# TensorE's address table read by half rounds of 16 slots, the next half's words loaded ahead

### Which function is being tuned?

```python
x, src, dst = _rec_inputs()          # src random, dst sorted, denser at low nodes
...
msg = h[src_l] * norm[:, None]
agg = jax.ops.segment_sum(msg, dst_l, num_segments=n)
...
x = _layernorm(x + _L0_gnn_ref(x, edge_index, ...), axis=-1)
x = _layernorm(x + _L1_gnn_ref(x, edge_index, ...), axis=-1)   # two convolutions
x = _layernorm(x + _L2_gnn_ref(x, edge_index, ...), axis=-1)   # four GRU steps
x = _layernorm(x + _L3_gnn_ref(x, ..., edge_index), axis=-1)   # two convolutions
```

### Which lines change?

The words of the table lie by half rounds: 2 words of window progress and 16 places, at a distance of 20 words. TensorE's sequencer loads 18 words per half round. Inside a group the words of the next half are loaded ahead of the current half's products; the group's first half is loaded at the start of the group, and in the last loop both halves of a round are loaded at the start of the round. The small products and VectorE's copy write the new layout, and the tiles behind TABW move by 256 bytes.

```diff
@@ -34,7 +34,8 @@
 NQ = -(-NWIN // QW)
 RING = 3
 PLACE = 128
-TW = SR + RB
+HS = 2 * SB
+TW, TP = HS + 2, HS + 4
 MAXSLOT = NWIN * (EC + 1)
 MAXROUND = MAXSLOT // SR + 1
 HALF = 0.5
@@ -137,19 +138,19 @@
-        TABW = at(24992, 4 * GB * TW, I32, 1)
-        ENDR = at(27296, NQ, I32, 1)
+        TABW = at(24992, 4 * 2 * GB * TP, I32, 1)
+        ENDR = at(27552, NQ, I32, 1)
...
@@ -565,8 +566,9 @@
                 dve.wait_ge(S["tables_mm"], g + 1)
                 dve.tensor_copy(W5O, ps[6][:, 0:2])
                 dve.tensor_scalar(IDX, ps[6][:, 2:4], SBASE, float(EC), ALU.add, ALU.min).then_inc(S["idx_ready"], 1)
-                dve.tensor_copy(TABW[:, bass.ds((g & 3) * (GB * TW), GB * TW)],
-                                ps[6][0:1, 8:8 + GB * TW]).then_inc(S["tables_read"], 1)
+                dve.tensor_copy(TABW[:, bass.ds((g & 3) * (2 * GB * TP), 2 * GB * TP)].rearrange(
+                                    "p (h s) -> p h s", s=TP)[:, :, 0:TW],
+                                ps[6][0:1, 8:8 + 2 * GB * TW].rearrange("p (h s) -> p h s", s=TW)).then_inc(S["tables_read"], 1)
                 dve.wait_ge(S["tables_read"], g + 1)
                 dve.tensor_scalar(MSK, IOW[:, 0:P], W5O[:, 1:2], None, ALU.is_ge).then_inc(S["key_step"], 1)
                 dve.tensor_scalar(SBASE, SBASE, float(GS), None, ALU.add)
@@ -908,13 +910,13 @@
                 for t in range(WT):
                     pe.matmul(ps[6][:, 0:4], CMP[:, t, :], DLT[:, t, :], start=t == 0, stop=t == WT - 1,
                               skip_group_check=True)
-                rows = ps[6][0:1, 8:8 + GB * TW].rearrange("p (r s) -> p r s", s=TW)
+                rows = ps[6][0:1, 8:8 + 2 * GB * TW].rearrange("p (h s) -> p h s", s=TW)
                 for t in range(WT):
-                    pe.matmul(rows[:, :, RB:TW], ADW[:, t:t + 1], CMP[:, t, :].rearrange("p (r s) -> p r s", s=SR),
+                    pe.matmul(rows[:, :, 2:TW], ADW[:, t:t + 1], CMP[:, t, :].rearrange("p (h s) -> p h s", s=HS),
                               start=t == 0, stop=t == WT - 1, skip_group_check=True)
                 for t in range(WT):
-                    i = pe.matmul(rows[:, :, 0:RB], QDW[:, t:t + 1],
-                                  CMP[:, t, SB - 1:GS:SB].rearrange("p (r s) -> p r s", s=RB),
+                    i = pe.matmul(rows[:, :, 0:2], QDW[:, t:t + 1],
+                                  CMP[:, t, SB - 1:GS:SB].rearrange("p (h s) -> p h s", s=2),
                                   start=t == 0, stop=t == WT - 1, skip_group_check=True)
                 i.then_inc(S["tables_mm"], 1)
 
@@ -944,24 +946,28 @@
             pe.sem_inc(S["slots_done"], SR)
             turn_keys(0)
 
-            rounds_made = [0]
-
-            def add_up(turn):
-
-                table = [pe.alloc_register(f"pe_table{rounds_made[0]}_{j}") for j in range(TW)]
-                pairs = [pe.alloc_register(f"pe_pairs{rounds_made[0]}_{j}") for j in range(RB)]
-                rounds_made[0] += 1
-                pe.load(table[0:TW - SB], TABW[0:1, bass.ds((turn & (4 * GB - 1)) * TW, TW - SB)])
-                for r in range(RB):
-                    if r == RB - 1:
-                        pe.load(table[TW - SB:TW], TABW[0:1, bass.ds((turn & (4 * GB - 1)) * TW + TW - SB, SB)])
-                    to = [places[:, bass.ds(pe.snap(table[RB + r * SB + i], donate=True, min_val=0,
+            halves_made = [0]
+
+            def table_of(turn, h):
+
+                table = [pe.alloc_register(f"pe_table{halves_made[0]}_{j}") for j in range(TW)]
+                halves_made[0] += 1
+                pe.load(table, TABW[0:1, bass.ds((turn & (4 * GB - 1)) * (2 * TP) + h * TP, TW)])
+                return table
+
+            def add_up(turn, h, table):
+
+                pairs = [pe.alloc_register(f"pe_pairs{halves_made[0]}_{j}") for j in range(2)]
+                halves_made[0] += 1
+                for k in range(2):
+                    r = 2 * h + k
+                    to = [places[:, bass.ds(pe.snap(table[2 + k * SB + i], donate=True, min_val=0,
                                                     max_val=4 * PLACE * (QW * RING - 1), guaranteed_mod_val=0,
                                                     out_of_modulus=4), 4 * WC)].bitcast(F32) for i in range(SB)]
                     for ap in to:
                         pe.lower_ap(ap)
-                    pe.reg_alu(pairs[r], table[r], 1, ALU.max)
-                    begun = pe.snap(pairs[r], min_val=1, max_val=NQ)
+                    pe.reg_alu(pairs[k], table[k], 1, ALU.max)
+                    begun = pe.snap(pairs[k], min_val=1, max_val=NQ)
                     pe.wait_ge(S["hot_ready"], turn * RB + r + 1)
                     pe.wait_ge(S["zeroed"], begun)
                     for i in range(SB):
@@ -972,15 +978,20 @@
             groups = pe.value_load(NRD[0:1, 1:2], min_val=EC // GS, max_val=MAXROUND // GB)
             with pe.Fori(0, groups) as g:
                 pe.wait_ge(S["tables_read"], g + 1)
-                add_up(g * GB)
-                tables(g + 1)
-                add_up(g * GB + 1)
-                add_up(g * GB + 2)
-                turn_keys(g + 1)
-                add_up(g * GB + 3)
+                now = table_of(g * GB, 0)
+                for h in range(2 * GB):
+                    after = table_of(g * GB + (h + 1) // 2, (h + 1) % 2) if h + 1 < 2 * GB else None
+                    add_up(g * GB + h // 2, h % 2, now)
+                    now = after
+                    if h == 1:
+                        tables(g + 1)
+                    if h == 5:
+                        turn_keys(g + 1)
             with pe.Fori(0, pe.snap(rounds - groups * GB, min_val=1, max_val=GB)) as i:
                 pe.wait_ge(S["tables_read"], groups + 1)
-                add_up(groups * GB + i)
+                first, second = table_of(groups * GB + i, 0), table_of(groups * GB + i, 1)
+                add_up(groups * GB + i, 0, first)
+                add_up(groups * GB + i, 1, second)
 
 
 
```

More of the change, by code:

```diff
@@ L139, in build @@
         KR = at(23956, 2 * 2 * GS, F16, P)
-        TABW = at(24992, 4 * GB * TW, I32, 1)
-        ENDR = at(27296, NQ, I32, 1)
[L142 to L152, removed]
+        TABW = at(24992, 4 * 2 * GB * TP, I32, 1)
+        ENDR = at(27552, NQ, I32, 1)
+        DLT = at(27868, WT * 4, F16, WP).rearrange("p (t k) -> p t k", k=4)
+        ADW = at(27908, 6, F16, WP)
+        QDW = at(27920, 6, F16, WP)
+        W5O = at(27932, 2)
+        IDX = at(27940, 2, I32)
+        SBASE = at(27948, 1)
+        ZR = at(27952, 1)
+        NRD = at(27956, 4, I32, 1)
+        PRE = at(27972, WT, F32, WP)
+        PCOL = at(27992, 1)
+        ZZ = at(27996, 128, F16)
         WCT = pre(0, 12 * D)
```

### What does the profiler show before the change?

The page is one execution under the profiler, slowest core; times in us unless marked ns, Lnnn a source line. Parts: engine busy times, 40 slices in busy tenths (PEclk is TensorE's granted clock), DMA queues, the critical chain, the costliest instruction groups (busy, mean ns, idle before and its releaser), DMA issues.

```text
span 1098.5 us, 15251 instructions
## 1 busy us (share of the span) xinstructions
PE 947.0 (86%) x5501; PEld 572.1 (52%) x5502; DVE 577.0 (53%) x1403; ACT 297.3 (27%) x412; POOL 37.0 (3%) x47
## 2 busy tenths in 40 slices
PE   5565555555699999999999999999999999899994
PEld 4455445444356557556545544554565455456552
DVE  7699989775547523257433232331332456534376
ACT  1114668998100011111122211211221334200000
POOL 2011210110000000000000000000000000000000
PEclk9566775555799999999999999999999999999997
DMA  4100000000000000000100000000000000000001
GB/s 112 38 10 9 14 14 10 9 9 0 10 21 27 22 1 1 8 20 26 30 1 1 1 15 1 1 1 15 1 1 24 10 20 15 13 1 1 13 23 31
DMA packets 21339, 15.82 MB, mean 14 GB/s; under 512 B 1511, under 2 KB 20384, under 8 KB 21288
## 3 DMA queue, kind: packets, MB, share of 16 engines
q1 hardware_dynamic: 20104, 12.49, 4.1%
q0 software_dynamic: 1184, 2.62, 0.9%
HBM read 10.96 MB, written 3.99 MB: 14 GB/s over the span
## 4 chain that ended last, share of the span: by engine, by line
PE 77%; DVE 10%; issue 5%; ACT 4%; DMA 4%; POOL 0%; ACTq 0%; DVEq 0%; POOLq 0%; SPq 0%
PE windows L1011 53%; PE windows L968 4%; DVE arena L637 4%; PE windows L1032 4%; PE windows L1033 4%; PE windows L1040 2%; ACT counts L1124 2%; PE windows L1034 2%; PE windows L1035 2%; DMA arena<-in_edges,arena 2%; PE bank L1068 1%; ACT windows L1130 1%; PE bank L1058 1%; PE windows L1043 1%; DMA arena<-counts 1%
## 5 line engine op out<-in xcount | busy, mean ns | idle before, releaser
L1011 PE MATMUL windows<-counts,arena 125*128 125x500 f16 (+1 forms) x3150 | 611.7, 352 | 2.8 <-DVE arena L730 2.8
L1011 PEld LDWEIGHTS windows<-counts,arena 125*128 125x128 f16 x3150 | 306.0, 97 | 282.5 <-issue 4.5
L968 PE MATMUL windows<-arena 125*128 125x125 f16 x1088 | 113.1, 283 | 86.9 <-DVE arena L637 56.1
L637 DVE TENSOR_TENSOR arena<-arena 125x2000 f16<-125x2000 f16 x136 | 155.9, 1196 | 27.2 <-PE windows L968 25.5
L968 PEld LDWEIGHTS windows<-arena 125*128 125x128 f16 x1088 | 96.9, 129 | 102.8 <-DVE arena L637 86.4
L1124 ACT ACTIVATE counts<-windows 126x1000 f32 (+1 forms) x78 | 79.1, 1014 | 74.5 <-PE windows L968 74.4
L729 DVE TENSOR_SCALAR arena<-bank 125x512 f16<-125x512 f32 (+1 forms) x21 | 13.3, 634 | 155.7 <-PE bank L1058 155.7
L1130 ACT ACTIVATE windows<-arena 128x1000 f32<-128x1000 f32 x76 | 76.5, 1007 | 2.4
L1181 ACT ACTIVATE arena<-bank 128x500 f32<-128x500 f32 (+1 forms) x42 | 22.6, 538 | 149.2 <-PE bank L1068 149.2
L1174 ACT ACTIVATE arena<-windows 128x500 f32<-128x500 f32 (+1 forms) x35 | 18.8, 537 | 155.8 <-PE windows L1035 129.3
L707 DVE SCALAR_TENSOR_TENSOR arena<-windows,arena 128x500 f32<-128x500 f32 (+1 forms) x21 | 13.9, 663 | 81.7 <-PE windows L1040 56.1
(11 more groups left out here) (248 smaller groups left out, 754.8 us busy)
## 6 DMA issues: line engine op xcount, KB each, us to landing
arena<-in_x SPq DMA_DIRECT2D x1, 1562.5 KB
arena<-in_x SPq DMA_DIRECT2D x4, 250.0 KB
x<-arena SPq DMA_DIRECT2D x4, 250.0 KB
arena<-x SPq DMA_DIRECT2D x4, 250.0 KB
out<-arena SPq DMA_DIRECT2D x4, 250.0 KB
gate_weights<-counts SPq DMA_DIRECT2D x1, 768.0 KB, 3.6
arena<-gate_weights SPq DMA_DIRECT2D x4, 192.0 KB
arena<-in_whht SPq DMA_DIRECT2D x4, 192.0 KB
```

The source lines that it names most:

```text
L637: dve.tensor_tensor(LM[:, r, :, 0:P, :], IO2.rearrange("p (a n) k -> p a n k", a=1).broadcast_to([P, SB, P, 2]), key.rearrange("p (j a k) ...
L968: pe.matmul(to[i], LM[:, r, i // 2, :, i % 2], LM[:, r, SB // 2 + i // 2, 0:WC, i % 2], start=False, stop=False, skip_group_check=True).th ...
L1011: i = pe.matmul(agg, part[:, k, :], AT[:, k, o_:o_ + m], start=k == 0 and q == 0, stop=k == NC - 1 and q == len(pin) - 1)
```

### How fast was the old version?

| what | value |
| --- | --- |
| time, median of 3 runs | 1100.3 us (1099.66 to 1100.72) |
| the profiled execution's own time | 1100.29 us |
| its span in the profile | 1098.5 us |
| TensorE busy | 947.0 us (86%) |
| VectorE busy | 577.0 us (53%) |
| ScalarE busy | 297.3 us (27%) |
| products of the build, L968 | 113.1 us busy, 1088 products |
| one-hot factors, L637 | 155.9 us busy, 136 instructions of 1196 ns |
| windows kept, L1124, and cleared, L1130 | 79.1 and 76.5 us busy |

### Did it help?

The kernel now needs 0.7% more time.

The changed kernel takes 1108.78 us (median of 4 runs, 1106.85 to 1108.91), the kernel before 1100.29 us beside it. The ratio is 1.007, with a 95% interval of 1.0055 to 1.0085: 8.5 us slower.

What follows compares the result with a forecast made beforehand. Inside the build loop VectorE bounds from 84 to 173 us, ScalarE from 173 to 273 us, with TensorE about 55% busy. Forecast: 1100.3 - 0.4 - 1.0 - 0.3 + 0.3 = 1098.9 us, range 1096.6 to 1101.0 us.

Steps and rivals of the forecast that it cites:

- about 1 us of a read can hide behind the products before it: At a round's start, products start 1.89 to 2.33 us after the product before; about 1 us of the read can hide.
- this pair in the last loop alone: Last loop reads both halves before its first product; its 2.33 us gap stays or grows by some 0.3 us.
- the same 36 words: Per round the same 36 words are read, in reads of 18 rather than 28 and 8.
- The gain of 1.0 us for ScalarE: ScalarE's keep at 179.99 us waited 1.19 us for products; about 1.0 us of that goes.
- 0.3 us later: Other waits of ScalarE on TensorE, after it becomes the limit, give perhaps 0.3 us.
- VectorE's term: From 84 to 173 us VectorE waits at most 1.4 us on TensorE, of which 0.4 is counted as gained.
- VectorE and ScalarE set the pace of the two stretches: VectorE busy 80.14 of 89 us from 84 to 173 us; ScalarE 94.02 of 100 us from 173 to 273.
- The strongest way to slower: Each half's read stalls mid-round; about 1 us in some rounds reaches ScalarE and tail: 1103 us; slower by over 0.2%: 0.12.
- Its 1103 us: Kernel time forecast if mid-round read stalls of about 1 us in some rounds reach ScalarE and the tail.

### Why was the prediction wrong?

The main cause of the measured 8.5 us is this: the change makes TensorE's sequencer do two table reads of 1.59 us in a row in front of a group's first products, and of each round's products in the last loop, and no new product begins meanwhile. The gap there grew to 3.7 to 3.8 us in the later half of the build (before: one read of 1.87 us, a gap of 2.2 to 2.3 us at the same places). Behind it ScalarE, which bounds the later half of the build, stood still for 1.2 to 2.3 us each time. With each half read directly before its own products, and the reads as many and as long, the kernel took 1101.14 us (ratio to before 1.0002); with only the first two reads of each group put side by side again it took 1109.06 us. So a loss of this size is taken away and brought back by the pair alone. The parts do not simply add up: with the other halves of a group read ahead as well, that kernel took 1106.42 us, and with the pairs of the last loop besides, which is the changed kernel, 1108.78. The pair also needs its long reads: at 20 words a read (1.36 us) and with every pair in place the kernel took 1100.51 us.

Point by point:

- The forecast said that about 1 us of a read can hide behind the products before it, once the words are loaded ahead. This step failed. A read takes place in the sequencer's own line of work, so "ahead" only means that it stands before the current half's products instead of behind them. Between two halves inside a group TensorE mostly stands still for 0.8 to 1.0 us in either order, ahead or in its own turn (112 to 138 us of both traces). The kernel before already hid its read of 8 words (592 ns): it began at 144.4 us, while 32 products ran in one piece from 143.30 to 146.82 us. Reading ahead did win something in one case only, 2.6 us, where two reads stood in a row at the group's start already (1109.06 to 1106.42 us), and with reads of 18 words it never made the kernel faster than own turns did. A group's first read has nothing to stand ahead of, and there the order puts a second one beside it. The forecast had seen this pair in the last loop alone, and priced it at 0.3 us; the gap grew from 2.33 to 3.81 us, by 1.48, in the last of two such rounds, and putting the last loop back ended the build 2.2 us sooner. It had overlooked the same pair at the start of each of eight groups.
- It took the reads of a round as the same 36 words and so as about the same time. They grew from 2466 to 3184 ns. A read of 18 words takes 1592 ns, one of 20 words 1361. By themselves the 718 ns a round cost about 2.5 us: with a read at the start and one in the middle of each round the kernel took 1098.64 us at 2468 ns a round and 1101.14 us at 3184. Against the kernel before that is no clear loss, as the cut into halves had won 1.8 us first. In the pair they weigh more: two reads of 1.36 us in a row left gaps of 3.25 us, and that kernel took 1100.51 us; it won time in the early part, and still lost some at each late group's start.
- The gain of 1.0 us for ScalarE, where it becomes the limit, and of 0.3 us later did not come. Its waits for TensorE in that stretch rose from 3.6 to 8.5 us, the last copy aside.
- VectorE's term was counted as 0.4 us gained of 1.4. Its waits for TensorE in the first stretch rose to 7.6 us, yet the stretch lost only 0.8 us, since its waits for the gather's DMA (6.9 us before) went away. The pair is not what raised them: with each half read in its own turn they are 7.0 us. That VectorE and ScalarE set the pace of the two stretches was right, and so was their order.
- The strongest way to slower named the right nature of a read, that it holds the sequencer, and the wrong place: the middle of a round. The kernel before with its reads cut at 20 and 16 words has a gap of 0.37 us there and took 1098.64 us. Its 1103 us was too low.
- Of the 8.5 us, 1.7 arise behind the build, together with a lower granted clock at the start of the layers (0.50 in place of 0.79) and at one later place (0.91 in place of 1.00). The same part was as long with each half read in its own turn (812.9 us, the kernel of 1101.14 us), and as short as before with the pair at each group's start (810.8 us, the kernel of 1109.06 us). So it does not follow the table reads. Why the clock differs between executions stays open.

### What carries over to other kernels?

Loading registers ahead pays only if the load runs beside something; look at how long the sequencer's own instructions take and whether they follow each other, since the busy rows leave them out and the profile may put a gap down to the engine whose signal came last. Here 3.71 us were put down to ScalarE, and two reads of TensorE's sequencer filled 3.2 us of them. When a loop is turned into one that works one step ahead, look at its first turn: that is where two steps' preparation stands together, and a short loop has many first turns. A producer with 45% of idle time can still set the end, if its idle time comes in one gap that is longer than what its consumer has in hand.

### What did the runs show of the hardware?

- A register load from SBUF by TensorE's sequencer took 592 ns for 8 words (the kernel before), 1106 for 16 and 1361 for 20 (the kernels with these cuts), 1874 for 28 (before): 79 ns and about 256 ns for each four words. Words left over cost nearly as much as a whole four, each: 18 words took 1592 ns (the changed kernel) and 30 took 2367. A load of 6 words that began off a multiple of 16 bytes took 1467 ns. That the fetches go by aligned fours is read out of these durations; nothing in the trace names it. The Trainium skill, "DMA: Bandwidth & Descriptors", Latency and other measured facts, gives a floor of about 600 ns for such a load. The traces go below it: in the kernel before, ScalarE's sequencer loaded one word 78 times at a median of 278 ns, and TensorE's loaded one in 315 ns, so no such floor holds here:

```profile
L1122 ACTq TENSOR_LOAD <-arena x78: 272/278/495, 47.3 to 268.1; - x78
L972 PEldq TENSOR_LOAD <-arena x1: 315/315/315, 48.4 to 48.4; - x1
```

- GpSimd's issue of an indirect gather took 1.77 to 1.92 us in the kernel before, where VectorE ran its one-hot instructions (L637) without a pause, and 0.94 to 1.10 us in the changed kernel, where VectorE waited for TensorE now and then. Here are one group's two issues and VectorE's first two instructions beside them, before and then after:

```profile
156.47 1.78 POOL L410 DMA_INDIRECT arena<-in_edges,arena  x1 [19.61 <-DVE arena L567]
158.56 1.91 POOL L410 DMA_INDIRECT arena<-in_edges,arena  x1 [0.30 <-issue]
156.24 2.31 DVE L637 TENSOR_TENSOR arena<-arena 125x2000 f16<-125x2000 f16 x2
```

```profile
157.99 0.94 POOL L411 DMA_INDIRECT arena<-in_edges,arena  x1 [21.35 <-DVE arena L568]
159.24 1.10 POOL L411 DMA_INDIRECT arena<-in_edges,arena  x1 [0.30 <-issue]
158.32 2.31 DVE L639 TENSOR_TENSOR arena<-arena 125x2000 f16<-125x2000 f16 x2 [0.48 <-PE windows L974]
```

  An issue that began beside an idle VectorE took 0.94 us. One that began while a one-hot instruction ran ended 0.8 us after that instruction did: before, it began at 156.47 us, the instruction of 156.24 us and 1.196 us ended at 157.44, and the issue at 158.25; after, 159.24, 159.5 and 160.34 (the instructions' starts are an estimate from the two pieces' 2.31 us). So an issue's time here depends on how much of VectorE's instruction is left when it begins. This goes with VectorE's vanished wait for the gather, so that 6 us of new waits in the early stretch were almost free. The Trainium skill, "SBUF — State Buffer", SBUF: two separate sides, says that VectorE and GpSimd share a pair of ports under an exclusive lock, held for a whole instruction; the durations agree with it, but no run here takes the lock away.
